# Graph network, second spline convolution: maxima stored in edge order and gathered per node instead of scattered into a node table

### What does this kernel compute?

```python
def _spline_conv(x, src, dst, pseudo, W, root, bias, num_nodes):
    basis, wi = _spline_basis(pseudo)
    xW = jnp.einsum('ni,kio->nko', x, W)
    gathered = xW[src[:, None], wi]
    msg = jnp.einsum('es,eso->eo', basis, gathered)
    agg = jax.ops.segment_max(msg, dst, num_segments=num_nodes)
    agg = jnp.where(jnp.isneginf(agg), 0.0, agg)
    return agg + x @ root + bias
...
x1 = jax.nn.relu(_spline_conv(x, src, dst, edge_attr, W1, root1, b1, N))
x2 = jax.nn.relu(_spline_conv(x1, src, dst, edge_attr, W2, root2, b2, N))
h = jnp.concatenate([x, x1, x2], axis=-1)
return h @ final_w + final_b
...
x = _layernorm(x + _L1_gnn_ref(...), axis=-1)
```

### Which lines change?

The second convolution's table becomes `mx_e1`, 50,177 rows in edge order. SyncE stores each block of `rows` with one direct DMA; the 7 scatters a block are gone, and so is the load of `nx`. The row `ZROW` gets the bias once; the 28 filling stores of this table go. The second node pass gathers with 14 indirect DMAs a block by `last_d`, where it read the table in order; its index loads are issued by ScalarE. The first convolution stays as it is.

```diff
-        mx_n = [dram(f"mx_n{k}", [2 * NP, D]) for k in range(2)]
+        mx_n = [dram("mx_n0", [2 * NP, D]), dram("mx_e1", [RS, D])]
...
+                            sp.dma_start(mx_n[1][ZROW:ZROW + 1, :], empty[1][0:1, 0, :]).then_inc(s_fill, 16)
                             for k in range(NU):
                                 sp.wait_ge(x_g[k % 2], 16 * UN * (k // 2 + 1))
                                 sp.dma_start(rows_of(xd_rows)[:, k * UN:(k + 1) * UN, :], gx[k % 2][:, :, :]).then_inc(x_st[k % 2], 16)
-                                for w in range(2):
-                                    sp.dma_start(blocks(mx_n[w][0:NP, :], TN)[k], empty[w][:, :, :]).then_inc(s_fill, 16)
+                                sp.dma_start(blocks(mx_n[0][0:NP, :], TN)[k], empty[0][:, :, :]).then_inc(s_fill, 16)
...
                                     if name == "conv2":
                                         sp.wait_ge(s_read1, 2 * (b + 1))
-                                        load_table(b + 2, u)
...
-                        whole(nx.rearrange("p (b t) -> p b t", t=T), node_d).then_inc(s_nx, 16)
+                        if with_q:
+                            whole(nx.rearrange("p (b t) -> p b t", t=T), node_d).then_inc(s_nx, 16)
+                        else:
+                            for b in range(NB):
+                                sp.wait_ge(s_rows, b + 1)
+                                sp.dma_start(blocks(into[0:NP, :])[b], rows[b % 2][:, :, :]).then_inc(s_sc[b % 2], 16)
+                            for u in range(2):
+                                sp.wait_ge(s_sc[u], 16 * H)
...
                         fetch(0)
                         fetch(1)
-                        pool.wait_ge(s_nx, 16)
+                        if with_q:
+                            pool.wait_ge(s_nx, 16)
                         for b in range(NB):
                             if b + 2 < NB:
                                 pool.wait_ge(s_z, (KS + 1 if with_q else KS) * (b + 1))
                                 fetch(b + 2)
-                            if b >= 2:
+                            if with_q and b >= 2:
                                 put(b - 2)
+                        if not with_q:
+                            return
                         put(NB - 2)
                         put(NB - 1)
...
-                            ge(dve, s_sc[u], T * 16 * i)
+                            ge(dve, s_sc[u], (T if with_q else 1) * 16 * i)
...
-        node_pass("conv2", mx_n[1][0:NP, :], None,
+        node_pass("conv2", mx_n[1][:, :], blocks(last_d, TN),
                   [("hb", lambda b: blocks(x1_rows, TN)[b][:, :, 0:D], slice(0, D)), ("hb", lambda b: blocks(y1_rows, TN)[b], slice(D, 2 * D))],
-                  [("o", lambda b: blocks(h_tab[0][0:NP, :], TN)[b]), ("o", lambda b: blocks(x2_rows, TN)[b])], stream=True)
+                  [("o", lambda b: blocks(h_tab[0][0:NP, :], TN)[b]), ("o", lambda b: blocks(x2_rows, TN)[b])])
```

More of the change, by code:

```diff
@@ L414, in _ @@
                             sp.wait_ge(s_out, n + 16)
-                            sp.wait_ge(s_fill, 16 * (1 + 2 * NU))
+                            sp.wait_ge(s_fill, 16 * (2 + NU))
                             for u in range(2):
@@ L1759, in conv_pass @@
                 s_ix, s_nx, s_co1, s_co2, s_tab = [cv(x) for x in ("index", "nodes", "coef1", "coef2", "tables")]
-                s_g, s_sc = sem2(f"{name}_gathered", keep=True), sem2(f"{name}_scattered", keep=True)
+                s_g, s_sc = sem2(f"{name}_gathered", keep=True), sem2(f"{name}_rows_out", keep=True)
                 s_z, s_zT, s_ze, s_pu, s_comb, s_cred = [cv(x) for x in ("scaled", "spread", "spread_copied", "multiplied",
```

### Where does the old version spend its time?

One profiled execution on the slowest core, in us unless ns is written; L12 is line 12 of the kernel. 1 busy time (PEld: TensorE's weight loads), 2 busy tenths in 40 slices (PEclk: granted clock), 3 DMA queues, 4 the chain that ended last, 5 costly groups with the idle time before them and its releaser, 6 DMA issues. The chain is left out here.

```text
span 11905.6 us, 102678 instructions
## 1 busy us (share of the span) xinstructions
PE 4643.0 (39%) x20741; PEld 3066.5 (26%) x20741; DVE 7891.2 (66%) x18080; ACT 2695.0 (23%) x6163; POOL 7716.1 (65%) x8043
## 2 busy tenths in 40 slices
PE   7988944979996888770000000000000000000000
PEld 2445523755556555560000000000000000000000
DVE  8877765557771677677666666667676666655558
ACT  1433422222222222231111111111111111111331
POOL 6536764747770677307676766767676676767665
PEclk9988965579996999885555555555555555555555
DMA  3211133441115211362222222222222222333223
GB/s 94 87 46 46 34 63 104 92 67 26 26 26 138 33 26 25 88 145 51 50 52 48 52 50 48 52 50 51 49 52 48 49 52 54 79 91 103 69 79 122
DMA packets 913987, 748.41 MB, mean 63 GB/s; under 512 B 683659, under 2 KB 686860, under 8 KB 913612
## 3 DMA queue, kind: packets, MB, share of 16 engines
q1 hardware_dynamic: 652844, 486.95, 14.3%
q0 software_dynamic: 257152, 259.02, 13.0%
q10 hardware_dynamic: 3744, 0.19, 0.0%
HBM read 391.39 MB, written 354.17 MB: 63 GB/s over the span
## 5 line engine op out<-in xcount | busy, mean ns | idle before, releaser
L317 POOL DMA_INDIRECT round_g<-h_tab,round_ix x3920 | 3698.4, 943 | 1887.4 <-issue 1706.3
L2138 PE MATMUL round_pC<-round_sc,round_A 128*128 128x64 f32 x560 | 184.7, 426 | 4840.9 <-DVE round_sc L2210 4840.9
L1846 PE MATMUL conv_pU<-spl,conv_zT 128*128 128x320 f32 (+2 forms) x4704 | 1537.5, 456 | 52.5 <-DVE conv_cmb L1966 49.0
L2138 PEld LDWEIGHTS round_pC<-round_sc,round_A 128*128 128x128 f32 x560 | 140.3, 311 | 4885.5 <-issue 4885.5
L2207 DVE TENSOR_TENSOR round_msg<-round_g,round_pW 128x896 f32<-128x896 f32 x280 | 471.6, 1684 | 1051.9 <-DMA round_g<-h_tab,round_ix 1051.9
L1846 PEld LDWEIGHTS conv_pU<-spl,conv_zT 128*128 128x128 f32 (+2 forms) x4704 | 825.3, 195 | 462.8 <-issue 244.9
L1803 POOL DMA_INDIRECT mx_n<-conv_rows,conv_nx x784 | 767.6, 979 | 264.3 <-issue 237.7
L2152 ACT ACTIVATE round_pF<-round_same 128x896 f32<-128x896 f32 x281 | 259.1, 922 | 1845.4 <-DVE round_sc L2210 1833.8
L1796 POOL DMA_INDIRECT conv_g<-y_rows,conv_ix x392 | 392.5, 1001 | 407.9 <-DMA conv_ix<-src_d 267.1
L431 POOL DMA_INDIRECT r_rows<-m_rr,pos_src x392 | 387.9, 990 | 369.6 <-ACT m_rr L595 252.0
L1890 ACT ACTIVATE conv_zT<-conv_pZ 128x256 f32<-128x256 f32 x784 | 299.2, 382 | 1446.1 <-PE conv_pZ L1836 1445.9
(11 more groups left out here) (375 smaller groups left out, 14097.4 us busy)
## 6 DMA issues: line engine op xcount, KB each, us to landing
h_tab<-round_rows SPq DMA_DIRECT2D x280, 448.0 KB, 2.6
round_g<-h_tab,round_ix POOLq DMA_INDIRECT x3920, 2.6
mx_n<-bysrc_empty SPq DMA_DIRECT2D x56, 448.0 KB
n_conv_ga<-mx_n SPq DMA_DIRECT2D x56, 448.0 KB, 3.8
pair_sums<-sum_rows SPq DMA_DIRECT2D x28, 896.0 KB
sum_g<-r_rows SPq DMA_DIRECT2D x28, 462.0 KB, 4.0
x_rows<-n_net_o SPq DMA_DIRECT2D x28, 455.0 KB, 3.6
xd_rows<-bysrc_gx SPq DMA_DIRECT2D x28, 448.0 KB, 2.5
```

The costliest lines, as they stand in the source:

```text
L317: pool.indirect_dma_start(out=dst[:, t, :], out_offset=None, in_=table, in_offset=bass.IndirectOffsetOnAxis(ap=idx[:, t:t + 1], axis=0)).t ...
L1846: x = t_.matmul(pU[par].rearrange("p j o -> p (j o)"), zT[par][0:w, k, :], splw[0:w, k, :], start=(k == 0), stop=(k == 2))
```

### How fast was the old version?

| | |
|---|---|
| time, median of 3 runs | 11907.91 us (11900.61 to 11917.48) |
| profiled execution, its own time | 11907.46 us |
| its span | 11905.6 us |
| DVE busy | 7891.2 us (66%) |
| POOL busy | 7716.1 us (65%) x8043 |
| PE busy | 4643.0 us (39%) |
| ACT busy | 2695.0 us (23%) |
| mean granted clock of TensorE, share of full speed | 0.659 |
| DMA packets | 913987, 748.41 MB, mean 63 GB/s |

### What was predicted before the run?

GpSimd's indirect DMAs were taken to pace the second convolution, then TensorE; the gathered node pass was priced by GpSimd plus a slower TensorE clock. -155 + 160 = +5 us gave 11913 us, range 11868 to 11962.

### Did it help?

New time over old: 0.9984, so close to no change.

The changed kernel takes 11893.68 us (11881.07 to 11906.76, 20 runs) against 11914.33 us (11893.2 to 11926.25, 20 runs) of the kernel before, run beside it: a ratio of 0.9984, 95% interval [0.9977, 0.9991], 20.7 us less. Behind that small number stand two large ones, and the starts of the passes show them. By tile, first the kernel before, then the changed kernel: the index load that opens each convolution pass (its last start is the second convolution's), VectorE's first instruction of the second node pass, the first load of the rounds that follow.

A forecast was written before the change was run, and what follows sets the result against it.

The forecast's parts named there:

- -155 us for the convolution: Second convolution: 146 us less from its blocks, and the last 14 scatters, about 15 us, become a short store.
- +160 us for the node pass: Second node pass: 140 us more from 28 blocks that now gather, plus the start, about 160 us.
- That GpSimd paces the convolution at 17.8 us a block: Second convolution before the change: 7 gathers and 7 scatters a block at 1.27 us each on GpSimd give 17.8 us.
- that TensorE would take over at 15.2 us: Second convolution without scatters: GpSimd needs 8.9 us a block, TensorE becomes the limit at 15.2 us, 146 us less.
- That GpSimd would pace the node pass: Second node pass: 14 gathers need at least 17.8 us a block against 13.5 us, 28 x 4.3 = 120 us more.
- the penalty for TensorE's clock: Second node pass: clock falls part of the way from 0.93 to 0.61, so 5 us more a block, 140 us.
- 18 to 20 us of start: Start of the second node pass: about 18 us more until the first gathered block has landed.
- The measure for the penalty: First network's node pass, with the same number of gathers: 19.2 us a block at a granted clock of 0.61.
- The filling stores dropped from the first sort: First sort: 28 filling stores fewer, beside a sort that TensorE and VectorE bound, counted as nothing.

The follow-up runs named there:

- the first part alone: Kernel before with only the convolution's maxima stored in edge order, node pass still reading its table in order: 11744.8 us against 11901.83 us, ratio 0.9865.
- the second alone: Kernel before with only the node pass changed, gathering 14 rows a block from another filled table, convolution still scattering: 12045.81 us against 11901.83 us, ratio 1.0121.

### Why was the prediction wrong?

The forecast was 11913 us (11868 to 11962), 5 us above the time of before, from -155 us for the convolution and +160 us for the node pass. The time, 11893.68 us, lies in that range, but the kernel got faster, by 20.7 us (ratio 0.9984, interval 0.9977 to 0.9991), where a little more was forecast. The main cause: the convolution's pass lost 161.0 us (1066.6 to 905.6 us) because GpSimd issues 7 indirect DMAs a block instead of 14, and the node pass behind it gained only 140.1 us (408.0 to 548.1 us) because it now issues 14 a block where it had none. With the first part alone the kernel was 157.0 us faster, with the second alone 144.0 us slower. Of the 25.9 us between forecast and measured difference of the two passes, 19.9 us lie in the node pass's term and 6.0 us in the convolution's.

- That GpSimd paces the convolution at 17.8 us a block, and that TensorE would take over at 15.2 us, for 155 us in all, held: 15.3 us a block, 161.0 us. That TensorE takes over is read from the trace (busy 242.28 of 260 us, its products with no idle time before them) and not tested. Of the 161.0 us, 142.9 us were gained up to the last block's rows and 18.1 us behind them, where the last 14 scatters had stood (28.2 us to the pass's end before, 10.1 us after). With 7 spare gathers a block in the scatters' place, 124.3 us came back. The other 36.7 us fit two things beyond the number of instructions: a scatter and the gather beside it took 1.28 and 1.31 us where gathers alone take 1.25 us (about 30 us), and the load of the scatter indices had held up the pass's start (about 6 us). Both are read from traces and not tested apart.
- That GpSimd would pace the node pass held. Two more gathers a block lengthened it by 63.4 us of the 70.8 us that they cost GpSimd; with half of the gathers it fell by 106.3 us, and GpSimd then waited 135.0 us for VectorE.
- The step that failed is the size of the node pass's term, and in it above all the penalty for TensorE's clock. GpSimd's own pace had been priced at 4.3 us more a block, 120 us; the forecast raised that to 5 us a block, 140 us, because TensorE's clock would drop between late gathers, and added 18 to 20 us of start. The clock did drop, from 0.88 over the pass to 0.77, and TensorE's busy time grew from 304.5 to 350.9 us. But a block took 18.06 us, and GpSimd's 14 gathers and their issue alone fill 18.03 us of that (386.6 + 118.3 = 504.9 us in 28 blocks). So the penalty found no time to appear in: the slower products fell into time in which TensorE waited anyway. The block cost 18.06 us instead of 13.51 us, 4.55 us more: 27.5 x 4.55 = 125.2 us instead of 140 us. The start until the first use of the table grew from 14.7 to 26.5 us, by 11.8 us and not by 18 to 20, since the streamed pass also needs its first loads and products; the end grew by 3.1 us.
- No experiment changed the clock alone, so that it cost nothing is read from the traces. One comparison supports it: with the node pass's half of the change alone, the clock over that pass was 0.74 and TensorE was busy 363.35 us, 12.4 us more than in the changed kernel, and the pass took 551.1 us, 3.0 us more, of which GpSimd's gathers account for 2.5 us.
- Without the penalty the forecast's own numbers give -155 + 120 + 18 = -17 us, the right sign. That the node pass's part of it, 138 us, comes within 2.1 us of the measured 140.1 us is partly luck: the blocks were priced 5 us too low, the start 6 us too high, and the 3.1 us at the end were left out.
- The measure for the penalty was bad: the node pass of the first graph network, which also issues 14 gathers a block and takes 19.2 us for one. Its TensorE was not idling between late gathers but busy 482.04 of 538 us, at a clock of 0.60. And GpSimd's own work and issue filled 512.8 us there too (390.87 + 121.9 us), 18.3 us a block; the rest are waits for index loads (61.0 us, of which 47.4 us lie ahead of the first gather) and for VectorE (11.6 us), where the new pass had 1.5 and 5.8 us. The window and GpSimd's waits from 1933 to 2471 us of the kernel before:

```profile
1933.00:2471.00 538.00, 482.04 (x2311) 401.98 (x2312) 267.33 (x633) 129.82 (x207) 390.87 (x392) 0.60 0.42 90
```

```profile
POOL n_net_ga L317 <- issue: 121.9, 379, 2.4
POOL n_net_ga L317 <- DMA n_net_ix<-last_s: 61.0, 9, 47.4
POOL n_net_ga L317 <- DVEq L1617: 11.6, 4, 3.8
```

- The filling stores dropped from the first sort were counted as nothing, and nothing was seen of them: with them the second convolution started at 3838.8 and 3852.4 us, without them between 3847.4 and 3861.5 us.

TensorE's granted clock fell from 0.88 to 0.77 of full speed, a mixture of its levels 1.2 and 2.4 GHz, once each block waited for its gathers. In windows of 3 us from 4900 to 5100 us of the changed kernel it falls to about 0.50 and rises to 1.00 again some ten times, in eleven blocks. By the Trainium skill (page "TensorE: Matmul & The Clock Gate", section "HAM oscillation — how this bites in real kernels") a TensorE whose wait for a DMA is long enough in every tile is slowed again in every tile; this trace agrees, with those falls.

### What carries over to other kernels?

Where a change takes instructions of the pacing engine out of one pass and puts as many into another (here 392 indirect DMAs each), the two do not cancel: each pass moves only between that engine's time and its next limit, here from 18.0 to 15.3 us in 56 blocks and from 13.5 to 18.06 us in 28. Price each pass by the engine that ends last in it, and add a penalty for a second engine only with a reason why it would not fall into that engine's idle time: TensorE's slower clock raised its work to 350.9 us in a pass of 548.1 us and cost nothing that could be seen. Where GpSimd did not pace, this stays open: with half of the gathers the pass had a clock of 0.82 and was 33.8 us longer than the streamed one, for reasons not separated. Before a neighbouring pass serves as a measure, look at how busy each engine is in it: the pass taken here had TensorE busy 482 of 538 us.

### What did the runs show of the hardware?

- An indirect gather of 128 rows of 256 bytes took GpSimd 0.938 to 0.945 us in the median and about 0.3 us of issue, a scatter 0.969 us. The means differ more, as single instructions take 1.0 to 1.9 us: 0.943 to 0.960 us in the second convolution where only gathers were issued, 1.001 us for the gathers among scatters and 0.975 us for these. The Trainium skill (page "DMA: Bandwidth & Descriptors", section "SWDGE vs HWDGE vs iDMA") has the descriptors of DMAs issued from GpSimd computed by software on that engine; the traces agree in so far as each such DMA took 0.94 to 1.00 us of GpSimd, while the streamed node pass, with plain DMAs from SyncE, shows GpSimd busy 0.00 us.
- In the node pass with only half of its gathers, their mean was 1.036 us; with 14 a block it was 0.986 us. The median was 0.944 us in both. Above it lie 0.6 us a block in both kernels, in single gathers of up to 1.86 us; what lengthens these isn't shown.
- Busy 242.28 of 260 us in the convolution, TensorE had a granted clock of 1.00; busy 220.61 of 260 us before, it had 0.97.
